# A quantiser pipelined over one more slot, with big loads moved to ScalarE's queue and into the first stage

## What was changed

A job now spans three slots: `quant_scale` in its slot, cast and `quant_rows` in the next, where the transposes are too, and the copies one slot later. In VectorE's slot the rows of keys and queries now come ahead of `quant_scale`. Key copies and their stores are a slot later, latents a slot earlier. The jobs sit in slots 1 to 3 of each four, the last three in 28 to 30. The big loads (x transposed, the first two quads, the first four quantised tiles and rows, one half of the quantised weight) are issued from ScalarE's list inside the first stage, into places that are free then; the feed-forward products begin in block 0 of the second stage where they began in block 2. The mask on GpSimd is two operations, each on the output of one exponential, where it was one on both.

```diff
-F_BLOCK = {2 + f: f for f in range(8)}
+F_BLOCK = {f: f for f in range(8)}
...
+        SLOT_OF = [4 * (k // 3) + k % 3 + (1 if k < 21 else 0) for k in range(24)]
+        job_in = lambda n: SLOT_OF.index(n) if n in SLOT_OF else None
...
+        def k_at(q):
+            return KV0 + 1024 * (q % 2) if q < 4 else (KV0 if q % 2 else KV1)
...
         @block.tensor
...
-                if i == 3 and 1 <= c < 7:
-                    latents(c + 1)
                 if n >= 4 and n < NT - 1:
                     keys_values(n)
                 if n % 2 == 1 and n >= 3:
                     query_transposes((n - 3) // 2)
+                if i == 2 and 1 <= c < 7:
+                    latents(c + 1)
...
         @block.scalar
...
+            def big_loads(n):
+                c, i = n // 4, n % 4
+                if i == 0 and 1 <= c < 7:
+                    e.wait_ge(p_qb, 2 * c)
+                    e.dma_start(out=A3(XT + 4096 * (c % 2), [[512, 8], [1, 512]]),
+                                in_=d_xt[c + 1]).then_inc(xt_ld[(c + 1) % 2], 16)
+                if n == 17:
+                    for i in range(2):
+                        e.wait_ge(st_k[i], 16 * 4)
+                        e.wait_ge(st_v[i], 16 * 4)
+                        e.wait_ge(st_q[i], 16 * 2)
+                    load_quad(e, 0)
+                if n == 19:
+                    load_quad(e, 1)
+                if n in (21, 23):
+                    if n == 21:
+                        for i in range(2):
+                            e.wait_ge(st_x[i], 16 * 3)
+                    for t in (n - 21, n - 20):
+                        e.dma_start(out=A(f_act(t), 1024), in_=s_x[t]).then_inc(fa_ld, 16)
+                if n == 25:
+                    for t in range(2):
+                        e.dma_start(out=A(f_x(t), 1024), in_=d_xo[t]).then_inc(fx_ld[0], 16)
+                if n == 29:
+                    for i in range(2):
+                        e.wait_ge(st_x[i], 16 * 6)
+                    load_wd(e, 0)
+
+            for n in range(NT):
                 c, i = n // 4, n % 4
                 qn = n % 2 == 0 and n >= 2
+                if job_in(n - 1) is not None:
+                    quantised(job_in(n - 1))
+                big_loads(n)
                 if qn:
                     query_squares(n // 2 - 1)
-                if i == 3 and 1 <= c < 7:
-                    latent_copy(c + 1)
                 if 4 <= n < NT:
                     key_values(n)
+                if i == 2 and 1 <= c < 7:
+                    latent_copy(c + 1)
                 if qn:
                     query_norm(n // 2 - 1)
...
-                if n >= 4:
-                    key_copy(n - 1)
...
+                if n >= 5:
+                    key_copy(n - 2)
+                if job_in(n - 2) is not None:
+                    transposed_copy(job_in(n - 2))
+            transposed_copy(23)
+            query_squares(15)
+            key_copy(30)
+            query_norm(15)
+            key_copy(31)
...
         @block.vector
...
                 if 4 <= n < NT:
                     key_sums(n)
+                if job_in(n - 1) is not None:
+                    quant_rows(job_in(n - 1))
+                if qn:
+                    query_rows(n // 2 - 1)
+                if 4 <= n < NT:
+                    key_rows(n)
                 if n % 2 == 1 and n >= 3:
                     query_copy((n - 3) // 2)
                 t = job_in(n)
...
-                if qn:
-                    query_rows(n // 2 - 1)
-                if 4 <= n < NT:
-                    key_rows(n)
-                if t is not None:
-                    quant_rows(t)
...
         @block.gpsimd
...
-                e.wait_ge(a_e, 2 * s + 2)
-                o = EB + 2048 * (s % 4)
...
+                for hp in range(2):
+                    e.wait_ge(a_e, 2 * s + hp + 1)
+                    o = EB + 2048 * (s % 4) + 1024 * hp
...
```

More of the change, by code:

```diff
@@ L221, in build_nc @@
         e_ln, gain, qg_c, kg_c, e_tie = [A(SM + i, 1) for i in range(5)]
-        KVB = [KV0, KV1]
         ident = A(IDN, 128)
@@ L244, in build_nc @@
         wd_ld = [sem(f"wd_ld{i}") for i in range(2)]
-        fa_ld, fx_ld, st_f = sem("fa_ld"), sem("fx_ld"), [sem(f"st_f{i}") for i in range(2)]
+        fa_ld, fx_ld, st_f = sem("fa_ld"), [sem("fx_ld0"), sem("fx_ld1")], [sem(f"st_f{i}") for i in range(2)]
         xt_ld = [sem(f"xt_ld{i}") for i in range(2)]
@@ L273, in build_nc @@
         block = es.enter_context(nc.Block())
[L277 to L280, removed]
+        JOBS = [("w", k // 3) if k % 3 == 2 else ("x", 2 * (k // 3) + k % 3) for k in range(24)]
+        SLOT_OF = [4 * (k // 3) + k % 3 + (1 if k < 21 else 0) for k in range(24)]
+        job_in = lambda n: SLOT_OF.index(n) if n in SLOT_OF else None
+        def k_at(q):
+            return KV0 + 1024 * (q % 2) if q < 4 else (KV0 if q % 2 else KV1)
         def f_act(t):
@@ L287, in f_x, with load_quad, load_wd @@
         def f_x(t):
-            return KV1 + 2048 + 1024 * (t % 2) + 4096 * (t // 2)
-        def kv_tile(q, tile, w, off=0):
-            return A(KVB[q % 2] + 128 * tile + off, w)
+            return KV1 + (6144 + 1024 * t if t < 2 else 2048 + 1024 * (t - 2))
+        def load_quad(e, q):
+            g, quad = q // 4, q % 4
+            w = 1024 * (g + 1)
+            b = k_at(q)
+            e.dma_start(out=A(QB + 512 * (q % 2), 512), in_=s_q[:, q, :]).then_inc(kv_ld[q % 2], 16)
+            e.dma_start(out=A(b, w), in_=s_k[:, quad, 0:w]).then_inc(kv_ld[q % 2], 16)
+            e.dma_start(out=A(b + 4096, w), in_=s_v[:, quad, 0:w]).then_inc(kv_ld[q % 2], 16)
+        def load_wd(e, half):
+            e.dma_start(out=A3(W + 6144 * half, [[512, 8], [1, 512]]), in_=s_w[half]).then_inc(wd_ld[half], 16)
         def unit_tile(u):
@@ L298, in _ @@
             e.dma_start(out=A3(WKV, [[128, 8], [1, 128]]), in_=d_wkv[:]).then_inc(wkv_ld, 16)
-            e.dma_start(out=A3(XT, [[512, 8], [1, 512]]), in_=d_xt[0]).then_inc(xt_ld[0], 16)
+            e.dma_start(out=A3(XT + 4096, [[512, 8], [1, 512]]), in_=d_xt[0]).then_inc(xt_ld[0], 16)
             e.dma_start(out=A(XR, 1024), in_=d_xr[0]).then_inc(xr_ld[0], 16)
@@ L305, in _ @@
             e.dma_start(out=kg_c, in_=d_kg[:]).then_inc(c_ld, 16)
-            e.dma_start(out=A3(XT + 4096, [[512, 8], [1, 512]]), in_=d_xt[1]).then_inc(xt_ld[1], 16)
+            e.dma_start(out=A3(XT, [[512, 8], [1, 512]]), in_=d_xt[1]).then_inc(xt_ld[1], 16)
             e.dma_start(out=A(XR + 1024, 1024), in_=d_xr[1]).then_inc(xr_ld[1], 16)
@@ L352, in _ @@
             for n in range(NT):
[L353 to L357, removed]
                 if n >= 4:
@@ L365, in _ @@
                                 in_=d_xo[m] if kind == "x" else d_fw[m]).then_inc(xo_ld[t % 2], 16)
+                if n % 2 == 0 and n >= 4:
+                    store_q(n // 2 - 2)
                 if n >= 4:
                     store_v(n)
[L368 to L394, removed]
@@ L395, in _ @@
-            for t in range(4):
-                e.dma_start(out=A(f_act(t), 1024), in_=s_x[t]).then_inc(fa_ld, 16)
+                if n >= 5:
+                    store_k(n - 2)
+                if job_in(n - 2) is not None:
+                    store_x(job_in(n - 2))
             store_q(14)
+            store_x(23)
+            store_k(30)
             store_k(31)
+            e.wait_ge(p_tx, 48)
+            e.wait_ge(p_qb, NO)
             for i in range(2):
                 e.wait_ge(st_x[i], 16 * 12)
-            e.wait_ge(p_tx, 48)
@@ L402, in _ @@
-            e.wait_ge(p_qb, NO)
-            load_wd(0)
+                e.wait_ge(st_k[i], 16 * 16)
+                e.wait_ge(st_v[i], 16 * 16)
+            e.wait_ge(st_q[0], 16 * 8)
+            load_wd(e, 1)
             store_q(15)
[L405 to L409, removed]
+            for t in (2, 3):
+                e.dma_start(out=A(f_x(t), 1024), in_=d_xo[t]).then_inc(fx_ld[1], 16)
@@ L410, in _ @@
+            e.wait_ge(st_q[1], 16 * 8)
             for half in range(2):
@@ L437, in _ @@
                         e.wait_ge(p_av, s + 1)
-                        load_quad(QUAD[s] + 2)
+                        load_quad(e, QUAD[s] + 2)
                 if b in F_BLOCK:
@@ L475, in latents @@
                     if c >= 2:
-                        e.wait_ge(a_tx, 2 * (3 * c - 1))
+                        e.wait_ge(a_tx, 6 * (c - 1))
                     else:
@@ L479, in latents @@
                 for k in range(8):
-                    t = mm(bank(0), A(WKV + 128 * k, 128), A(XT + 4096 * (c % 2) + 512 * k, 512),
+                    t = mm(bank(0), A(WKV + 128 * k, 128), A(XT + 4096 * (1 - c % 2) + 512 * k, 512),
                            k == 0, k == 7)
@@ L506, in queries @@
                 for k in range(8):
-                    own = A(XT + 4096 * (c % 2) + 512 * k + 256 * (j % 2) + 64, 128)
+                    own = A(XT + 4096 * (1 - c % 2) + 512 * k + 256 * (j % 2) + 64, 128)
```

(43 more changed lines are left out.)

## The program it belongs to

```python
x = L0_attn_x
xn = _layernorm(x, axis=-1)
x = x + _L0_attn_ref(xn, ...) + _L0_ffn_ref(xn, ...)

# _L0_attn_ref(x = xn)
q = (x @ Wq).reshape(b, t, H, HD).transpose(0, 2, 1, 3);  q = rms_norm(q, q_g)
kv = x @ Wkv
k = (kv @ Wk).reshape(b, t, H, ROPE).transpose(0, 2, 1, 3);  k = rms_norm(k, k_g)
v_c = (kv @ Wv).reshape(b, t, H, HD - ROPE).transpose(0, 2, 1, 3)
scores = jnp.einsum('bhtr,bhsr->bhts', q[..., :ROPE], k) / math.sqrt(HD)   # causal mask follows
out_c = jnp.einsum('bhts,bhsd->bhtd', softmax(scores), v_c)                # padded with ROPE zeros
return out.reshape(b, t, d) @ Wo

# _L0_ffn_ref(x = xn): rows of x and of weight go through _mx_quantize
scales = jnp.maximum(jnp.max(jnp.abs(blocks), axis=-1) / FP6_E2M3_MAX, eps)   # blocks of 32
q = _nearest_on_grid(blocks / scales[..., None], _GRID)                       # 6-bit grid
out = (xq * xs) @ (wq * ws).T + bias
```

## Baseline

| | |
|---|---|
| median of 3 runs | 1466.03 us (1458.52 to 1486.84) |
| profiled execution, its own time | 1453.73 us |
| its span, slowest core | 1452.2 us (cores 1438.4 to 1452.2) |
| TensorE busy (matmul) | 1347.6 us, 93% |
| VectorE, ScalarE, GpSimd busy | 968.6, 703.2, 181.3 us |
| share of the chain that ended last | PE 72%, DVE 7%, DMA 6%, issue 5%, ACT 4%, SPq 3%, POOL 2% |
| first stage | to about 472 us; the second follows after a gap |

### Its profile

How to read it: one execution, slowest core, us unless ns; L and a number is a source line. 1 busy time by engine, 2 the same in 40 slices (tenths; PEclk the granted TensorE clock), 3 DMA queues, 4 the chain that set the end, 5 groups by cost and what they waited for, 6 DMA issues and landing times.

```text
span 1452.2 us, 21685 instructions; the slowest of 8 cores (1438.4 to 1452.2 us)
## 1 busy us (share of the span) xinstructions
PE 1347.6 (93%) x7216; PEld 533.5 (37%) x7216; DVE 968.6 (67%) x893; ACT 703.2 (48%) x977; POOL 181.3 (12%) x100
## 2 busy tenths in 40 slices
PE   7888988998999589999999999999999999999999
PEld 3344444444444334423333333333323323232343
DVE  2666647657656444678888686867787988878600
ACT  1233433333333333556666656565666666656400
POOL 0000000000000112312323030220401203030000
PEclk9989999999999799999999999999999999999999
DMA  8636656456553762421332213040403003010120
GB/s 279 195 121 198 182 146 223 160 158 229 165 161 101 241 230 81 152 84 59 115 116 102 72 68 131 8 160 8 160 9 136 32 26 135 9 37 8 37 87 29
DMA packets 83851, 168.78 MB, mean 116 GB/s; under 512 B 5152, under 2 KB 54560, under 8 KB 79136
## 3 DMA queue, kind: packets, MB, share of 16 engines
q1 hardware_dynamic: 83744, 167.40, 34.4%
HBM read 123.34 MB, written 44.04 MB: 115 GB/s over the span
## 4 chain that ended last, share of the span: by engine, by line
PE 72%; DVE 7%; DMA 6%; issue 5%; ACT 4%; SPq 3%; POOL 2%; DVEq 0%; ACTq 0%; POOLq 0%
PE psB L461 28%; PE psB L462 21%; PE psA L462 13%; PE psA L461 9%; DMA arena<-xo 4%; POOL arena L1076 2%; ACT arena L834 2%; ACT arena L805 1%; DMA s_v<-arena 1%; SPq L311 1%; DVE arena L882 1%; DVE arena L867 1%; DMA s_q<-arena 1%; DVE arena L916 1%; DVE arena L868 1%
## 5 line engine op out<-in xcount | busy, mean ns | idle before, releaser
L999 DVE TENSOR_TENSOR arena<-arena 128x2048 f32<-128x2048 f32 (+7 forms) x292 | 603.3, 2066 | 97.6 <-ACT arena L834 58.7
L461 PE MATMUL psB<-arena 128*128 128x512 f32 (+1 forms) x1088 | 512.4, 612 | 14.1 <-DMA arena<-wkv 7.0
L462 PE MATMUL psB<-arena 128*32 128x512 f32 (+9 forms) x3456 | 456.6, 535 | 18.5 <-POOL arena L1076 15.1
L834 ACT ACTIVATE arena<-psA 128x1024 f32<-128x1024 f32 x344 | 341.9, 1021 | 197.1 <-PE psA L462 101.5
L462 PE MATMUL psA<-arena 32*128 32x512 f32 (+7 forms) x1792 | 322.8, 565 | 13.7 <-DMA arena<-s_v 11.2
L461 PEld LDWEIGHTS psB<-arena 128*128 128x128 f32 x1088 | 198.5, 195 | 287.2 <-issue 285.9
L461 PE MATMUL psA<-arena 128*128 128x512 f32 x496 | 234.7, 628 | 44.7 <-DVE arena L910 21.4
L1076 POOL TENSOR_TENSOR arena<-arena 128x512 f32<-128x512 f32 (+1 forms) x80 | 130.5, 1636 | 1132.1 <-ACT arena L834 1114.1
L462 PEld LDWEIGHTS psB<-arena 128*32 128x32 f32 (+1 forms) x3456 | 138.2, 128 | 265.4 <-issue 255.2
L834 ACT ACTIVATE arena<-psB 128x1024 f32<-128x1024 f32 x168 | 171.6, 1021 | 97.2 <-PE psA L462 93.2
L462 PEld LDWEIGHTS psA<-arena 32*128 32x128 f32 (+1 forms) x1792 | 111.9, 181 | 162.0 <-issue 157.2
(11 more groups left out here) (69 smaller groups left out, 530.3 us busy)
## 6 DMA issues: line engine op xcount, KB each, us to landing
arena<-xt SPq DMA_DIRECT2D x8, 2048.0 KB, 12.0
arena<-xr SPq DMA_DIRECT2D x32, 512.0 KB, 6.5
arena<-xo SPq DMA_DIRECT2D x32, 512.0 KB, 6.3
s_v<-arena SPq DMA_DIRECT2D x32, 256.0 KB, 5.0
s_k<-arena SPq DMA_DIRECT2D x32, 256.0 KB, 3.2
s_x<-arena SPq DMA_DIRECT2D x16, 512.0 KB, 4.0
arena<-s_x SPq DMA_DIRECT2D x16, 512.0 KB, 5.6
out<-arena SPq DMA_DIRECT2D x32, 256.0 KB, 2.4
```

The source lines that it names most:

```text
L461: return e.matmul(out, w, x, start=start, stop=stop)
L462: return e.matmul(out, w, x, start=start, stop=stop, skip_group_check=True, tile_position=tp)
L834: e.activation(A(o, 1024), bank3(2 * (k % 3), 0, [[1, 1024]]), AF.Exp).then_inc(a_e, 1)
L999: t = e.tensor_tensor(a3, a3, A3(src + ec, [[512, 4], [1, w]]), OP.add)
```

## Measured

Run time went down by 6.1%.

The changed kernel takes 1378.91 us (median of 4 runs: 1376.76, 1378.12, 1379.7 and 1465.68) where the kernel before takes 1469.12 us (median of 4; a fourth run, 1472.21 us, has joined the three whose median was 1466.03); the ratio is 0.9386, with a 95% interval of 0.9341 to 0.9432. The profiled executions took 1376.76 and 1453.73 us, their spans 1375.2 and 1452.2 us. (Some executions, whatever the kernel, show one die at a lower granted clock than the other; comparisons leave them out, and where only such executions were to be had, the text reads the cores of the undisturbed die or of the undisturbed pair and says so.)

What follows compares the result with a forecast made beforehand. TensorE, 93% busy, was taken to bound both stages, so its idle time counts. Gains of 27 us (first-stage waits), 17 (stage change) and 6 (mask) sum to 50: 1466 - 50 = 1416 us, range 1392 to 1442.

Steps and rivals of the forecast that it cites:

- A third of the 40.9 us to stay: First stage: of TensorE's waits for key rows (21.4 us) and copies (19.5 us), a third stays; gain 27 us.
- lost speed only at the stage change: Between the stages: low clock costs 2.5 us in a window at 0.71 and 1.6 in one at 0.50.
- The stage change: Between the stages: with data already loaded, nearly all waiting and lost speed goes, some 5 us stay; gain 17 us.
- The mask: GpSimd's mask in two operations: the first half starts an exponential earlier; gain 6 of 14.4 us.
- The way to a slower kernel that was feared: First stage: cast loop stops TensorE 3 us in each of 24 jobs, 72 us, giving 1474 us; slower had chance 0.05.

## Looking back

### Why the prediction was wrong

Forecast were 1416 us, between 1392 and 1442, from 1466 before; measured are 1378.91 us against 1469.12 before. The direction was right, the gain of 50 us too small: two terms of the first stage, its waits and its clock, were mis-sized or missing. The main cause of the gain is the new order of the slots: with the order alone, loads and mask as before, the kernel took 1385.39 us, and its first stage was as short as that of the whole change (413.3 us against 415.5, where the kernel before needed 476.1).

- **"A third of the 40.9 us to stay" failed.** TensorE had two recurring waits in the first stage, 21.4 us for key rows and 19.5 us of latents waiting for ScalarE's copies. The prediction saw a loop between ScalarE's cast and VectorE, a little shorter than TensorE's slot, and let a third of the two waits stay, a gain of 27 us. They fell to 1.6 us for key rows and nothing for the latents, and TensorE's idle time in the first stage fell by 41.5 us in all. One new cost stands against that: the key transposes, whose copy is now a slot later, wait 7.5 us for it where they waited 1.4. ScalarE does wait for VectorE before its cast, longer than it did (108.8 us against 77.1; the row of the kernel before, then that of the changed kernel), but of this only the 7.5 us reach TensorE, as the key copy stands behind the cast in ScalarE's list:

```profile
L793 ACT ACTIVATE q8buf<-arena 128x1024 fp8e4<-128x1024 f32 x24 | 27.6, 1148 | 77.1 <-DVE arena L890 77.1
...
L766 ACT ACTIVATE q8buf<-arena 128x1024 fp8e4<-128x1024 f32 x24 | 27.6, 1149 | 108.8 <-DVE arena L913 108.8
```

- **The clock of the first stage was left out of the sum.** The prediction charged lost speed only at the stage change (4.1 us). In the first stage TensorE's busy time fell from 413.7 to 394.6 us for the same products, 19.1 us. Windows of 4 us of the kernel before show the pattern (TensorE busy, clock, DMA share, GB/s):

```profile
84.00:88.00 4.00, 0.60 (x3) 0.77 0.00 0
88.00:92.00 4.00, 4.00 (x8) 0.50 0.70 235
92.00:96.00 4.00, 4.00 (x9) 0.88 0.08 32
96.00:100.00 4.00, 4.00 (x16) 1.00 0.00 0
...
132.00:136.00 4.00, 1.26 (x7) 1.00 0.17 49
136.00:140.00 4.00, 4.00 (x11) 1.00 1.02 330
```

  TensorE waits from 82.4 to 87.4 us, and runs at 0.50, the lower of its two levels (1.2 GHz of 2.4), from 88 to 92 us, before the clock comes back. Not every wait does this: after one of 2.74 us that ended at 135.2 us the clock stayed at 1.00. In all, the first stage of the kernel before has 44.4 us at 0.50 on this core, that of the changed kernel 3.4 us on its slowest core. Useless products put into the waits of the kernel before made it faster, by a ratio of 0.9923, with a clock of 1.00 on core 0 in four of the five 60 us windows from 120 us on (0.94 to 0.97 before) and its first exponential 12 us earlier. The Trainium skill's page "TensorE: Matmul & The Clock Gate" (What's actually happening) says that a gate sets the clock by how busy the engine has lately been; the rows from 84 to 100 us agree.

  41.5 us of idle time and 19.1 us of clock make 60.6 us, where 27 were forecast: 33.6 us more, 14.5 of them idle time and 19.1 clock. All else together gave 16.4 us (77.0 less 60.6) where 23 were forecast: 6.6 us less. So the traces stand 27 us over the forecast of 50; the medians stand 40 over it, and the 13 us between come from the spread of the kernel before, which no trace shows.

- **The stage change was sized about rightly, in part by luck.** Forecast were 17 us, from loads that are there when the second stage begins. The gap before the first exponential shrank from 13.0 to 1.2 us, and the second stage by 4.6 us. But 4.1 us of the gap go with the order alone (8.9 us of gap are left there). And in the profile of the loads by themselves, in the old order, the first exponential hardly moved (479.9 against 480.4 us on core 1, 486.9 against 489.2 on core 0): the first stage was 6 us longer, for a reason that stays open, and took back what the gap gave. One run with the loads alone took 1449.28 us, where the kernel before took 1461.63 to 1481.93 on that chip, so they seem to gain something; how much is not shown.

- **The mask failed in sign.** Forecast was a gain of 6 us from splitting GpSimd's mask into two operations, the first of which starts earlier. An operation on half of 512 columns took 1.50 us where the whole took 2.00, and the last half ends later (2.40 us behind the second exponential, 2.19 with the mask whole), and TensorE's wait for the mask grew (15.5 us with the mask in one operation, 21.4 split, on the same core). The cost in time is small: three cores of equal clock ended 1.5 to 2.5 us earlier with the mask whole, and whole-kernel times left it open.

- **The way to a slower kernel that was feared, a loop that stops TensorE, does exist, but in the old order.** With key rows made early and nothing else changed, the latents' wait for copies grew from 16.3 to 67.0 us on one core and die 0 became 36 us slower. With the whole change but for late key rows, that die was 45.5 us faster than before. So what opens the loop is among the other parts of the change, the extra slot for cast and copies above all, which was not run without the new places of latents and key copies; the early key rows pay only on top of it, by an amount that stays open.

### What to carry to other kernels

When engines run their lists slot by slot and TensorE waits a little in many slots, look for the loop that goes round through one slot: moving one step forward alone may only push the wait to the next step, and make it longer (67.0 us here). Give the tail of the side job a slot of its own, and let whoever shares its bank wait for a copy that is a slot older. And price short waits of TensorE, in the sum, at more than their length: here 41.5 us of idle time took 19.1 us of clock with them.

### What the runs showed of the hardware that was not expected

Filling idle time with products whose results are thrown away made a kernel faster (0.9923 of its time). The same run had a steady 0.81 on cores 2 to 7 between 120 and 240 us, with TensorE 60.00 of 60 us busy in both 60 us windows, while cores 0 and 1 had 0.94 to 1.00: keeping TensorE busy does not by itself secure the full clock. And GpSimd's time for the mask's elementwise product does not follow its width: 2.00 us for 512 columns, 1.50 for each half of these, but 1.09 for the whole operations of 256 columns and 1.08 for their halves.
